# GpSimd's long splits, casts and subtractions issued in pieces: a two-layer perceiver block on eight cores

## The chip, the cores and the metric

The kernel runs on one Trainium2 chip, on all 8 of its cores, and each core works on its own 8 of the 64 batch entries; the cores don't talk to each other. The metric is the device time of one execution in microseconds (us), which is that of the slowest core. In the profile PE is TensorE's matrix product and PEld its loading of weights, DVE is the vector engine, ACT the scalar engine, POOL is GpSimd and SP the engine that issues most transfers.

## The reference

`x` is (64, 32, 256), and the context is (64, 257, 128). Six stages each add to `x` what they compute of its layer norm:

```python
x = x + L0_xattn(layernorm(x), ctx)   # 16 heads of 128, 8 key/value heads, masked softmax over 257 keys
x = x + L0_attn(layernorm(x))         # 32 query, 4 key/value heads of 64, rotary, causal over 32 tokens
x = x + L0_ffn(layernorm(x))          # 32 experts, 4 used per token, 256 -> 2*96 -> 256, SiLU gate
x = x + L1_xattn(layernorm(x), ctx)   # 16 heads of 128, queries and keys with an RMS norm
x = x + L1_attn(layernorm(x))         # 8-bit activations, ternary weights, rotary; then a SiLU FFN
x = x + L1_ffn(layernorm(x))          # weights looked up in a table of 16 values, 256 -> 688 -> 256
```

Everything is float32. Where products need more precision than TensorE's fast float32 form gives, the kernel splits each operand into its leading bits (`head`) and what is left (`rest = src - head`) and adds three products: head*head, head*rest, rest*head.

## The kernel before

A core has 256 tokens in two tiles of 128 rows (NT = 2). `build` (from L2765) makes stage objects, and `run` (L78) lets each engine go through the stages in one fixed order written out by hand; there is no planner. Engines wait on each other by semaphores only, so each engine's queue is strictly in order and work of different stages runs side by side.

What matters here is which work GpSimd has and what stands beside it:

- **First cross-attention** (`xattn_batches`, L556), eight batch entries one after another. Per entry TensorE makes the scores (L780) and the DVE takes their maxima (L637, from PSUM) and scales them (L639). ScalarE makes the exponentials (L724). The DVE then inverts the sums (L651), multiplies by a flag (L655) and scales the probabilities (L646). TensorE transposes them (L824) and multiplies by the context (L791, L793), and at the end of a tile projects (L804). Between these steps the DVE, ScalarE and GpSimd look up the weights of the last stage (`LookUp`, L233): GpSimd and ScalarE make pairs of table values (L348, L342), the DVE tests index bits (L330, L306) and picks by predicated copies (L364). In the same stretch GpSimd does `centre` (L601: the context less its last key, L607, in two instructions), `gpsimd_weights` (L973: the split of the next keys' weights, one cast and one subtraction of 2048 columns) and `Meanwhile.gpsimd` (L899: five subtractions of 1024 columns for the QKV weights, each behind a ScalarE cast).
- **Self-attention** (`self_attention`, L1051), beside which the squares of the keys are summed (`KeyNorms`, L908; DVE L1009). GpSimd subtracts the context's rests (`gpsimd_rests`, L957, two instructions), multiplies by sines (L1106, in 20 instructions of 256 columns and fewer) and then splits the first two groups of experts (`early_parts`, L1481: per group three casts and three subtractions of 768 columns). The DVE's rotation is L1128, L1135 and L1137.
- **Experts** (L1401): from the third group on, ScalarE casts, the DVE subtracts two of three parts and GpSimd the third (`gpsimd`, L1512).
- **Queries of the second cross-attention** (`l1x_queries`, L1818): per head TensorE (L1941), DVE copy (L1881), ScalarE square (L1920), TensorE (L1932); after every fourth head the DVE sums (L1894, L1897) and adds a constant to 8 columns (L1900). GpSimd meanwhile splits the up weights (`split_up`, L2060: a cast and a subtraction of 2048 columns) and then takes the roots (L1862).
- **Second cross-attention**: GpSimd splits the looked-up weights in 16 pieces of 268 columns (`BlockWeights.gpsimd`, L2069), a cast and a subtraction each. The change doesn't touch these.

`leading_bits` (L167) and `rest_of` (L172) are the cast and the subtraction; their instructions carry the lines 169 and 174 wherever they are called from.

Of the kernel before, what the change touches and what calls it, by code (L numbers as in the profile page):

```python
# [15 lines left out]
P = 128  # L16
CORES = 8
B, S, D = 64 // CORES, 32, 256
# [7 lines left out]
CD, CS = 128, 257  # L26
# [140 lines left out]
def leading_bits(eng, src, head):  # L167

    return eng.tensor_copy(head.bitcast(F32R), src)


def rest_of(eng, src, head, rest):  # L172

    return eng.tensor_tensor(rest.bitcast(F32R), src, head, ALU.subtract)  # L174


def split(eng, src, head, rest, sem, n):
# [44 lines left out]
def roots(pl, eng, layer):  # L222

    for t in range(NT):
        tile_root(pl, eng, layer, t)
# [330 lines left out]
def xattn_batches(pl, name, low, end, y_off, masked, normed=False, meanwhile=None, closing=None, tail=None):  # L556
# [44 lines left out]
    def centre(eng):  # L601


        eng.wait_ge(sm["ctx_in"], 32)
        for n in range(2):
            b = slice(n * B // 2, (n + 1) * B // 2)
            eng.tensor_tensor(ctxn[:, b, :, :], ctxn[:, b, :, :], lastb[:, b, None, :].to_broadcast([P, B // 2, 2, CD]),  # L607
                              ALU.subtract).then_inc(pl.centred, 1)

    def store_centred(eng):  # L610
        eng.wait_ge(pl.centred, 2)
# [228 lines left out]
class Meanwhile:  # L840
# [58 lines left out]
    def gpsimd(self, eng):  # L899
        for n in range(self.NW):  # L900
            if n == self.GPSIMD_PAIRS_BEFORE:
                self.look_up.gpsimd_pairs(eng, self.look_up.WHOLE)
            eng.wait_ge(self.heads, n + 1)
            head, rest, raw = self.piece(n)
            rest_of(eng, raw, head, rest).then_inc(self.rests, 1)


class KeyNorms:  # L908
# [48 lines left out]
    def gpsimd_rests(self, eng):  # L957
        pl, s = self.pl, self.s

        eng.memset(self.sums[:, self.NC - 1, :], 1.0).then_inc(s["ctx_rest"], 1)  # L960
        for n in range(2):
            c = slice(n * self.R // 2, (n + 1) * self.R // 2)
            eng.wait_ge(s["ctx_head"], n + 1)
            rest_of(eng, pl.ctxT[:, c], self.head[:, c], self.rest[:, c]).then_inc(s["ctx_rest"], 1)

    def scalar_heads(self, eng):
        pl, s = self.pl, self.s
# [5 lines left out]
    def gpsimd_weights(self, eng):  # L973
        s = self.s
        eng.wait_ge(s["wk_loaded"], 16)
        leading_bits(eng, self.wk_loaded[:, :], self.wk_head[:, :]).then_inc(s["wk_head"], 1)
        eng.wait_ge(s["wk_head"], 1)
        rest_of(eng, self.wk_loaded[:, :], self.wk_head[:, :], self.wk_rest[:, :]).then_inc(s["wk_rest"], 1)

    def keys(self, eng, n):  # L980
        c, a = divmod(n, self.QUADS)
# [419 lines left out]
class Experts:  # L1401
# [79 lines left out]
    def early_parts(self, eng):  # L1481

        s = self.s
        for j in range(2):
            head, rest, loaded = self.slots[j]
            eng.wait_ge(self.w_in[j], 16)
            for n in range(3):
                c = self.part(n)
                leading_bits(eng, loaded[:, c], head[:, c]).then_inc(s["w_head"], 1)
                eng.wait_ge(s["w_head"], 3 * j + n + 1)  # L1490
                rest_of(eng, loaded[:, c], head[:, c], rest[:, c]).then_inc(s["wd_rest" if n == 2 else "w_rest"], 1)

    def heads(self, eng, j, *parts):
        head, _, loaded = self.slots[j % self.SLOTS]
# [16 lines left out]

    def gpsimd(self, eng):  # L1512
        roots(self.pl, eng, 2)
        for j in range(2, self.GROUPS):
            self.rests(eng, j, 2)

# [481 lines left out]
class BlockWeights:  # L2000
# [59 lines left out]
    def split_up(self, eng):  # L2060
        pl, s = self.pl, self.s
        eng.wait_ge(self.down, Experts.UNITS)
        eng.memset(self.ones[:, :], 1.0).then_inc(s["split"], 1)
        eng.wait_ge(s["w_in"], 64)
        leading_bits(eng, self.up_loaded[:, :, :], pl.up[0][:, :, :]).then_inc(s["split"], 1)
        eng.wait_ge(s["split"], 2)
        rest_of(eng, self.up_loaded[:, :, :], pl.up[0][:, :, :], pl.up[1][:, :, :]).then_inc(s["split"], 1)

    def gpsimd(self, eng):  # L2069
        pl, s = self.pl, self.s  # L2070
# [800 lines left out]
```

## Time and profile before

| | |
|---|---|
| median of 3 runs (lowest, highest) | 523.18 us (514.13, 542.88) |
| the profiled execution: its time | 510.29 us |
| its span, slowest core (3) / fastest core (7) | 508.5 / 497.2 us |
| busy, share of the span: PE, PEld, DVE | 82%, 59%, 67% |
| ACT, POOL | 49%, 29% |
| GpSimd's instructions | 145 |
| chain that ended last, by engine: PE, DVE, ACT, issue | 45%, 34%, 8%, 8% |

Busy shares are means over stages with different limits. The time of an instruction runs from its start to its end and can hold a wait for something that is not a semaphore; only an unusually long instance shows that. The chain that ended last is followed back from the last instruction, at each step to what released it.

### The profile page before, as it was taken

The page shows a single profiled execution, that of the slowest core. Times are in us where ns is not written, and L with a number is a line of the kernel's source. Part 1 is how long each engine was busy: PE and PEld are TensorE (multiplying, and loading weights), DVE is VectorE, ACT ScalarE, POOL GpSimd, SP SyncE. Part 2 cuts the span into 40 slices and gives each one's busy share as a digit, 9 for nine tenths or more (in the row PEclk, how much of TensorE's full clock was granted, in tenths as well). Part 3 has the DMA queues.
Part 4 walks back from the last instruction along what each step waited for, and adds up shares of the span by engine and source line. Part 5 has one row for each costly group of instructions (what it writes and reads, how often), then busy time and mean ns, then how long its engine had stood idle before and what let it go on. Part 6 is the DMA issues. An engine that isn't in the chain of part 4 may idle for free.

```text
span 508.5 us, 6989 instructions; the slowest of 8 cores (497.2 to 508.5 us)
## 1 busy us (share of the span) xinstructions
PE 415.3 (82%) x2457; PEld 300.4 (59%) x2457; DVE 341.7 (67%) x749; ACT 249.8 (49%) x516; POOL 146.5 (29%) x145
## 2 busy tenths in 40 slices
PE   0699995996979989879879789987878998937676
PEld 0698442463747666566668779975534565715365
DVE  0898899698493969959755575526577854376452
ACT  0688563666274637624445445262476865121220
POOL 0454515346235046900001212016141332101000
PEclk9999798799798999989898999999997999956798
DMA  7992310000004005020039545090000000000000
GB/s 232 342 325 89 131 76 0 1 1 1 0 2 165 1 4 186 1 95 0 1 105 339 177 135 209 11 299 28 1 0 3 0 0 3 0 0 1 0 0 22
DMA packets 7026, 37.97 MB, mean 75 GB/s; under 512 B 2080, under 2 KB 2720, under 8 KB 4048
## 3 DMA queue, kind: packets, MB, share of 16 engines
q1 hardware_dynamic: 6704, 37.25, 21.4%
q8 instruction: 20, 0.33, 0.2%
q10 hardware_dynamic: 288, 0.27, 0.2%
q14 instruction: 14, 0.11, 0.1%
HBM read 36.21 MB, written 1.31 MB: 74 GB/s over the span
## 4 chain that ended last, share of the span: by engine, by line
PE 45%; DVE 34%; ACT 8%; issue 8%; DMA 4%; POOL 1%; DVEq 0%; SPq 0%; ACTq 0%; POOLq 0%
PE ps L201 6%; PE ps L804 5%; PE ps L203 5%; PE ps L202 5%; DVE lu_pair L364 5%; DVE kn_sums L1009 3%; DVE lut_weights L364 3%; PE ps L776 3%; DVE l0x_prob L646 3%; PE ps L1941 3%; PE ps L793 2%; DVE ex_h L1642 2%; DMA lu_index<-L_idx 2%; PE ps L791 2%; PE ps L1339 2%
## 5 line engine op out<-in xcount | busy, mean ns | idle before, releaser
L1001 ACT ACTIVATE kn_squares<-ps 128x512 f32<-128x512 f32 (+1 forms) x68 | 40.4, 598 | 26.6 <-PE ps L203 21.9
L1009 DVE TENSOR_REDUCE kn_sums<-kn_squares 128x4 f32<-128x512 f32 (+1 forms) x68 | 42.6, 675 | 9.6 <-ACT kn_squares L1001 9.6
L174 POOL TENSOR_TENSOR ex_rest<-ex_loaded,ex_head 128x768 fp32r<-128x768 f32 x12 | 22.3, 1859 | 46.9 <-ACT ex_head L1501 46.4
L219 POOL TENSOR_TENSOR rstd_all<-veps_all,minus_half 128x1 f32<-128x1 f32 x12 | 6.9, 574 | 95.2 <-DVE veps_all L213 95.1
L201 PE MATMUL ps<-kn_wk_head,kn_ctx_head 128*128 128x512 f32 (+1 forms) x68 | 30.2, 445 | 3.3 <-ACT kn_squares L1001 2.5
L348 POOL TENSOR_SCALAR lu_pair<-lu_low_bit,lu_difference,lu_table 128x536 f32<-128x536 int32 x18 | 21.1, 1178 | 32.3 <-DVE lu_pair L364 32.3
L780 PE MATMUL ps<-ctxT,QO 128*128 128x257 f32 x64 | 25.9, 492 | 3.8 <-ACT l0x_prob L724 3.8
L724 ACT ACTIVATE l0x_prob<-ps,l0x_nb 128x257 f32<-128x257 f32 x32 | 14.9, 472 | 26.1 <-DVE l0x_nb L639 26.1
L202 PE MATMUL ps<-kn_wk_rest,kn_ctx_head 128*128 128x512 f32 (+1 forms) x68 | 26.8, 394 | 0.0
L203 PE MATMUL ps<-kn_wk_head,kn_ctx_rest 128*128 128x512 f32 (+1 forms) x68 | 26.8, 394 | 0.0
L776 PE MATMUL ps<-ctxT,QO 128*128 128x257 f32 x64 | 23.5, 450 | 3.8 <-DVE l1x_mx L626 3.8
L1106 POOL TENSOR_TENSOR sa_rsin<-sa_qk,sin 128x256 f32<-128x256 f32 (+1 forms) x20 | 14.9, 776 | 35.1 <-ACT sa_qk L1237 35.1
L364 DVE COPY_PREDICATED lu_pair<-lu_bit,lu_pair 128x536 f32<-128x536 int32 x24 | 20.1, 839 | 5.6 <-ACT lu_pair L342 3.7
L201 PEld LDWEIGHTS ps<-kn_wk_head,kn_ctx_head 128*128 128x128 f32 (+1 forms) x68 | 12.3, 181 | 19.5 <-issue 9.8
L201 PE MATMUL ps<-ex_head,ex_xT_head 128*128 128x384 f32 x64 | 23.7, 370 | 0.0
L174 DVE TENSOR_TENSOR ex_hT_rest<-ps,ex_hT_head 128x384 fp32r<-128x384 f32 x16 | 8.9, 558 | 20.6 <-ACT ex_hT_head L1666 20.6
L203 PE MATMUL ps<-ex_head,ex_xT_rest 128*128 128x384 f32 x64 | 22.0, 343 | 0.0
L202 PE MATMUL ps<-ex_rest,ex_xT_head 128*128 128x384 f32 x64 | 22.0, 343 | 0.0
L342 ACT ACTIVATE lu_pair<-lu_low_bit,lu_table,lu_difference 128x536 f32<-128x536 int32 x24 | 19.5, 827 | 2.6 <-DVE lut_weights L364 2.6
L174 POOL TENSOR_TENSOR sa_wqkv_rest<-sa_wqkv_loaded,sa_wqkv_head 128x1024 fp32r<-128x1024 f32 x5 | 12.0, 2401 | 25.1 <-ACT sa_wqkv_head L884 25.1
L646 DVE TENSOR_SCALAR l0x_prob<-l0x_prob,l0x_rfl 128x256 f32<-128x256 f32 x32 | 18.7, 627 | 0.6
L724 ACT ACTIVATE l1x_prob<-l1x_prob,l1x_nb,rq 128x257 f32<-128x257 f32 x32 | 18.8, 590 | 0.5 <-DVE l1x_nb L629 0.5
(343 smaller groups left out, 1185.6 us busy)
## 6 DMA issues: line engine op xcount, KB each, us to landing
ex_loaded<-L_experts SPq DMA_DIRECT2D x8, 1152.0 KB, 7.3
sa_wqkv_loaded<-L_wqkvT SPq DMA_DIRECT2D x1, 2560.0 KB, 26.3
s_wo<-L_Wo SPq DMA_DIRECT2D x1, 2048.0 KB, 21.0
sa_wo<-L_woT SPq DMA_DIRECT2D x1, 2048.0 KB, 8.2
lw_wo<-L_Wo SPq DMA_DIRECT2D x1, 2048.0 KB, 18.8
l1q_wq<-L_WqT SPq DMA_DIRECT2D x1, 2048.0 KB, 7.5
s_wqT<-L_WqT SPq DMA_DIRECT2D x1, 1536.0 KB, 14.6
lu_index<-L_idx SPq DMA_DIRECT2D x1, 1340.0 KB, 23.7
```

Source lines behind the costliest of these rows:

```text
L174: return eng.tensor_tensor(rest.bitcast(F32R), src, head, ALU.subtract)
L201: eng.matmul(out, r[0][0], r[1][0], start=start, stop=False)
L202: eng.matmul(out, r[0][0], r[1][1], start=False, stop=False)
L203: return eng.matmul(out, r[0][1], r[1][0], start=False, stop=stop)
L364: eng.copy_predicated(self.value(c, to), self.bit_of(c, bit), self.value(c, other)).then_inc(self.chosen, 1)
L646: eng.tensor_scalar(prob[q][:, g, 0:CS - 1], prob[q][:, g, 0:CS - 1], factor[q][:, g:g + 1], None, ALU.mult).then_inc(sm["norm"], 1)
L724: eng.activation(prob[p][:, g, :], src, ACT.Exp, bias=nb[p][:, g:g + 1], scale=scale, accum_out=sums[p][:, g:g + 1]).then_inc(sm["exp"], 1)
L776: eng.matmul(ps[:, g % 2, 0:CS], q, ctxT, start=True, stop=True).then_inc(sm["scored"], 1)
L780: mm = eng.matmul(ps[:, g, 0:CS], q, ctxT, start=True, stop=not masked)
L804: mm = eng.matmul(ps[:, TL, D:2 * D], Y[t][:, h, :], Bw[:, h, :], start=(h == lo), stop=(h == hi - 1))
L1001: eng.activation(self.squares[n % self.RING][0:m, :], self.pl.ps[0:m, self.BANKS[n % 2], :], ACT.Square).then_inc(s["squared"], 1)
L1009: eng.tensor_reduce(self.sums[0:m, c, a * GQ:(a + 1) * GQ], self.squares[n % self.RING][0:m, :].rearrange("p (h d) -> p h d", h=GQ), AX.X, ...
```

## The change

In ten places one long GpSimd instruction becomes several that follow each other with no wait between them; only the last one sets the semaphore that the single one set. A new helper, `in_pieces`, cuts the last axis of its tiles. The pieces of a subtraction have 256 columns in all (257 in the context's rests), those of a cast 512 (384 in the experts' parts). The centring of the context becomes eight instructions of 256 columns, one for each batch entry. Altogether GpSimd has 77 more instructions. What is computed, the queues and the order on every engine stay as they were; the other engines' programs are untouched.

```diff
--- before.py
+++ after.py
@@ -172,6 +172,17 @@
 def rest_of(eng, src, head, rest):
 
     return eng.tensor_tensor(rest.bitcast(F32R), src, head, ALU.subtract)
+
+
+def in_pieces(step, eng, width, *tiles):
+
+
+
+    total = tiles[0].shape[-1]
+    for a in range(0, total, width):
+        c = slice(a, min(a + width, total))
+        last = step(eng, *(x[:, c] if len(x.shape) == 2 else x[:, :, c] for x in tiles))
+    return last
 
 
 def split(eng, src, head, rest, sem, n):
@@ -604,8 +615,9 @@
         eng.wait_ge(sm["ctx_in"], 32)
         for n in range(2):
             b = slice(n * B // 2, (n + 1) * B // 2)
-            eng.tensor_tensor(ctxn[:, b, :, :], ctxn[:, b, :, :], lastb[:, b, None, :].to_broadcast([P, B // 2, 2, CD]),
-                              ALU.subtract).then_inc(pl.centred, 1)
+            for i in range(b.start, b.stop):
+                last = eng.tensor_tensor(ctxn[:, i, :, :], ctxn[:, i, :, :], lastb[:, i, None, :].to_broadcast([P, 2, CD]), ALU.subtract)
+            last.then_inc(pl.centred, 1)
 
     def store_centred(eng):
         eng.wait_ge(pl.centred, 2)
@@ -902,7 +914,7 @@
                 self.look_up.gpsimd_pairs(eng, self.look_up.WHOLE)
             eng.wait_ge(self.heads, n + 1)
             head, rest, raw = self.piece(n)
-            rest_of(eng, raw, head, rest).then_inc(self.rests, 1)
+            in_pieces(rest_of, eng, 128, raw, head, rest).then_inc(self.rests, 1)
 
 
 class KeyNorms:
@@ -961,7 +973,7 @@
         for n in range(2):
             c = slice(n * self.R // 2, (n + 1) * self.R // 2)
             eng.wait_ge(s["ctx_head"], n + 1)
-            rest_of(eng, pl.ctxT[:, c], self.head[:, c], self.rest[:, c]).then_inc(s["ctx_rest"], 1)
+            in_pieces(rest_of, eng, CS, pl.ctxT[:, c], self.head[:, c], self.rest[:, c]).then_inc(s["ctx_rest"], 1)
 
     def scalar_heads(self, eng):
         pl, s = self.pl, self.s
@@ -973,9 +985,9 @@
     def gpsimd_weights(self, eng):
         s = self.s
         eng.wait_ge(s["wk_loaded"], 16)
-        leading_bits(eng, self.wk_loaded[:, :], self.wk_head[:, :]).then_inc(s["wk_head"], 1)
+        in_pieces(leading_bits, eng, 512, self.wk_loaded[:, :], self.wk_head[:, :]).then_inc(s["wk_head"], 1)
         eng.wait_ge(s["wk_head"], 1)
-        rest_of(eng, self.wk_loaded[:, :], self.wk_head[:, :], self.wk_rest[:, :]).then_inc(s["wk_rest"], 1)
+        in_pieces(rest_of, eng, 256, self.wk_loaded[:, :], self.wk_head[:, :], self.wk_rest[:, :]).then_inc(s["wk_rest"], 1)
 
     def keys(self, eng, n):
         c, a = divmod(n, self.QUADS)
@@ -1486,9 +1498,9 @@
             eng.wait_ge(self.w_in[j], 16)
             for n in range(3):
                 c = self.part(n)
-                leading_bits(eng, loaded[:, c], head[:, c]).then_inc(s["w_head"], 1)
+                in_pieces(leading_bits, eng, 384, loaded[:, c], head[:, c]).then_inc(s["w_head"], 1)
                 eng.wait_ge(s["w_head"], 3 * j + n + 1)
-                rest_of(eng, loaded[:, c], head[:, c], rest[:, c]).then_inc(s["wd_rest" if n == 2 else "w_rest"], 1)
+                in_pieces(rest_of, eng, 256, loaded[:, c], head[:, c], rest[:, c]).then_inc(s["wd_rest" if n == 2 else "w_rest"], 1)
 
     def heads(self, eng, j, *parts):
         head, _, loaded = self.slots[j % self.SLOTS]
@@ -1511,8 +1523,11 @@
 
     def gpsimd(self, eng):
         roots(self.pl, eng, 2)
+        c = self.part(2)
         for j in range(2, self.GROUPS):
-            self.rests(eng, j, 2)
+            head, rest, loaded = self.slots[j % self.SLOTS]
+            eng.wait_ge(self.s["w_head"], 3 * j + 3)
+            in_pieces(rest_of, eng, 256, loaded[:, c], head[:, c], rest[:, c]).then_inc(self.s["wd_rest"], 1)
 
 
 
@@ -2062,9 +2077,9 @@
         eng.wait_ge(self.down, Experts.UNITS)
         eng.memset(self.ones[:, :], 1.0).then_inc(s["split"], 1)
         eng.wait_ge(s["w_in"], 64)
-        leading_bits(eng, self.up_loaded[:, :, :], pl.up[0][:, :, :]).then_inc(s["split"], 1)
+        in_pieces(leading_bits, eng, 256, self.up_loaded[:, :, :], pl.up[0][:, :, :]).then_inc(s["split"], 1)
         eng.wait_ge(s["split"], 2)
-        rest_of(eng, self.up_loaded[:, :, :], pl.up[0][:, :, :], pl.up[1][:, :, :]).then_inc(s["split"], 1)
+        in_pieces(rest_of, eng, 128, self.up_loaded[:, :, :], pl.up[0][:, :, :], pl.up[1][:, :, :]).then_inc(s["split"], 1)
 
     def gpsimd(self, eng):
         pl, s = self.pl, self.s
```

## Rows read from the trace of the kernel before

**Rows 1.** Cores: span in us, mean granted TensorE clock.

```profile
core 1: 507.4 us, clock 0.919
...
core 3: 508.5 us, clock 0.926
core 4: 507.5 us, clock 0.909
```

**Rows 2.** Busy time 54 to 124 us, core 3: each engine, PEclk, DMA share, GB/s.

```profile
54.00:124.00 70.00, 57.88 (x207) 31.23 (x205) 60.23 (x126) 43.69 (x104) 29.51 (x16) 0.88 0.07 26
```

**Rows 3.** Chain that ended last, 54 to 140 us: shares by line.

```profile
by line: DVE l0x_prob L646 16.4%; PE ps L804 14.7%; DVE lu_pair L364 8.3%; DVE l0x_mx L637 7.6%; DVE lut_weights L364 6.4%; issue 5.5%; ACT lu_pair L342 5.2%; DVE lu_bit L330 4.9%; PE ps L780 4.8%; DVE l0x_rfl L655 4.8%; PE ps L793 3.3%; AC
```

**Rows 4.** DVE, cross-attention: ns min/median/max, or start us, us, instruction.

```profile
L646 DVE TENSOR_SCALAR l0x_prob<-l0x_prob,l0x_rfl x32: 343/353/4674, 54.5 to 121.5; 128x256 f32<-128x256 f32 x32
L655 DVE TENSOR_SCALAR l0x_rfl<-l0x_rinv,any_valid x16: 228/229/1666, 54.3 to 121.0; 128x2 f32<-128x2 f32 x16
...
L330 DVE TENSOR_SCALAR lu_bit<-lu_index x18: 419/426/2586, 18.1 to 84.8; 128x536 int32<-128x536 int32 x18
...
L364 DVE COPY_PREDICATED lu_pair<-lu_bit,lu_pair x24: 754/766/1220, 20.3 to 103.5; 128x536 f32<-128x536 int32 x24
...
79.23 4.94 DVE L646 TENSOR_SCALAR l0x_prob<-l0x_prob,l0x_rfl 128x256 f32<-128x256 f32 x2
...
98.48 2.65 DVE L646 TENSOR_SCALAR l0x_prob<-l0x_prob,l0x_rfl 128x256 f32<-128x256 f32 x2
...
117.35 2.54 DVE L364 COPY_PREDICATED lut_weights<-lu_late_bit,lu_pair 128x536 f32<-128x536 uint8 x1
...
121.23 2.71 DVE L646 TENSOR_SCALAR l0x_prob<-l0x_prob,l0x_rfl 128x256 f32<-128x256 f32 x2
```

**Rows 5.** Timeline of POOL, and TensorE's first product that reads the context (tile view).

```profile
57.69 4.93 POOL L607 TENSOR_TENSOR l0x_ctx<-l0x_ctx,l0x_last_key 128x1024 f32<-128x1024 f32 x2 [4.74 <-DMA l0x_last_key<-ctx_last]
...
79.26 4.50 POOL L174 TENSOR_TENSOR kn_wk_rest<-kn_wk_loaded,kn_wk_head 128x2048 fp32r<-128x2048 f32 x1
...
L791 PE MATMUL ps<-l0x_pT,l0x_ctx x16: 592/667/1221, 64.3 to 125.7; 128*128 128x512 f32 x16
```

**Rows 6.** DVE, rotation in the self-attention: ns min/median/max; timeline.

```profile
L1135 DVE TENSOR_TENSOR sa_rot<-sa_rot,sa_rsin x2: 2277/2744/3210, 168.3 to 203.2; 128x2048 f32<-128x2048 f32 x2
...
L1137 DVE TENSOR_TENSOR sa_kd<-sa_rot,sa_rsin x4: 412/727/2053, 170.5 to 207.3; 128x256 f32<-128x256 f32 x4
...
206.34 3.02 DVE L1137 TENSOR_TENSOR sa_kd<-sa_rot,sa_rsin 128x256 f32<-128x256 f32 x2
```

**Rows 7.** L1900 on cores 3, 1 and 4; core 3's chain, 340 to 350 us.

```profile
L1900 DVE TENSOR_SCALAR l1q_qs<-l1q_qs x4: 174/176/3455, 344.8 to 368.3; 128x8 f32<-128x8 f32 x4
...
L1900 DVE TENSOR_SCALAR l1q_qs<-l1q_qs x4: 175/176/1449, 344.7 to 366.2; 128x8 f32<-128x8 f32 x4
...
L1900 DVE TENSOR_SCALAR l1q_qs<-l1q_qs x4: 174/175/2406, 346.0 to 368.4; 128x8 f32<-128x8 f32 x4
...
345.29 2.88 issue
```

**Rows 8.** POOL's groups by shape: busy us, mean ns, idle before.

```profile
L174 POOL TENSOR_TENSOR lf_rest<-lut_weights,lf_head 128x268 fp32r<-128x268 f32 x16 | 12.0, 752 | 1.3
...
L174 POOL TENSOR_TENSOR kn_wk_rest<-kn_wk_loaded,kn_wk_head 128x2048 fp32r<-128x2048 f32 x1 | 4.5, 4497 | 0.1
...
L169 POOL CAST kn_wk_head<-kn_wk_loaded 128x2048 fp32r<-128x2048 f32 x1 | 1.9, 1942 | 0.0
```

**Rows 9.** POOL and DVE at 190 us: timeline, and L1160's ns min/median/max.

```profile
189.88 0.73 POOL L1106 TENSOR_TENSOR sa_rsin<-sa_qk,sin 128x256 f32<-128x256 f32 x1
...
L1160 DVE TENSOR_TENSOR sa_sc<-sa_sc,sa_rinv x2: 1225/1462/1699, 190.0 to 231.9; 128x1024 f32<-128x1024 f32 x2
...
190.58 1.71 POOL L1106 TENSOR_TENSOR sa_rsin<-sa_qk,sin 128x256 f32<-128x256 f32 x1
```

**Rows 10.** Chain that ended last, 120 to 130 us: start us, us, what.

```profile
123.99 0.45 PE ps L824 x2
```

## The prediction

> **What bounds the kernel now.** I read the cores first, then the chain of work that ended last, then that chain stage by stage beside what GpSimd did in the same microseconds. The cores lie close together: core 3 is the slowest and cores 1 and 4 end 1 us before it [rows 1], so a gain counts only where all three have it. The stage that matters is the first cross-attention, 54 to 124 us. The vector engine (DVE) is busy for 60.2 of these 70 us [rows 2], and the chain from 54 to 140 us goes mostly through it: the scaling of the probabilities (L646) and the predicated copies of the look-up (L364) lead [rows 3]. GpSimd (POOL) is busy for less than half of that time and is not the bound. But the DVE's busy time holds waits. One scaling takes 4.67 us where the median is 0.35, a 2-column product (L655) 1.67 against 0.23, a bit test 2.59 against 0.42 [rows 4]. Each of these lies under one long GpSimd instruction: the 4.67 us one begins 0.03 us before the 4.50 us subtraction of the key weights and ends 0.15 us after it [rows 4, 5]. So a GpSimd instruction shuts out a DVE instruction that needs the same access, until just before its end. The reader is to see in these rows that the DVE is not slow there; it is held.
>
> What it loses on the chain in this stage, each from the longest or merged row less the normal one: bit test 2.17; L655 1.44; L646 4.32; copy 1.22 - 0.77 = 0.45; pairs of L646 at 98.5 and 121.2 (normal pair: 2 x 0.35 less 0.08 of overlap = 0.62) 2.03 and 2.09; copy at 117.4: 2.54 - 0.77 = 1.77. Sum 14.3 us [rows 4]. Later: the rotation L1135 0.93 and its pair L1137 3.02 - 0.75 (two of 0.41, overlapping) = 2.27 [rows 6]; and in the query stage L1900 3.28 on core 3, 1.27 on core 1, 2.23 on core 4, which shows as 2.88 us of idle issue in core 3's chain [rows 7]. The naive view is that pieces give all of this back. They don't, and the rest of this text is about how much.
>
> **What a piece costs.** A two-input subtraction of 2048 columns takes 4.497 us and one of 268 columns 0.752 [rows 8]: 2.10 ns a column and 0.19 us fixed. 256 columns then take 0.73, which is what L1106 takes for 256 [rows 9]. The next one starts 0.03 us before the end of the one before (190.58 against 190.61), so the pitch is 0.70. A cast of 2048 takes 1.942 [rows 8]; with the same 0.19 fixed, one of 512 takes 0.63 and one of 384 0.52.
> How long is the DVE held by one? The L646 above ends, less its own 0.35, at 83.55; the GpSimd instruction ends at 83.76 [rows 4, 5]. So it is held for all but the last 0.2 us: 0.53 for a 256-column subtraction, 0.43 for a 512-column cast, 0.33 for a 384-column one. Between two back-to-back GpSimd instructions a waiting DVE instruction does get in: L1160, begun at 190.00 under one of them, takes 0.47 more than its 1.23, and the GpSimd instruction that follows takes 1.71 in place of 0.73, since it waits in its turn [rows 9]. Hence the model of the sum: turn and turn about, one DVE instruction per piece. The held time is not made smaller: 8 x 0.53 = 4.2 us for the key weights' subtraction, against 4.3 in one. It is only dealt out, and what is saved is what falls beside DVE work that doesn't need the access (reductions of PSUM such as L637, reciprocals) or beside an idle DVE.
>
> The Trainium skill's page "SBUF — State Buffer", section "Who interferes with whom", puts it harder: GpSimd and such a DVE instruction share one port pair, and whichever issues first has it for the whole instruction. By that, a piece would hold 0.73 and not 0.53, and pieces would cost more than the whole did; that is the third rival below. The row with 0.2 us at the end left free speaks against it.
>
> **Part by part, on core 3.**
> Key weights (cast in 4, subtraction in 8): the DVE work from 77 us on is dense (L655, two L646, three bit tests, two maxima, copies), so nearly every piece meets one: 4 x 0.43 + 8 x 0.53 = 6.0, less two maxima that cover a piece each (1.1) and 0.2 for reciprocals: 4.7 against 1.44 + 4.32 = 5.76. Gain 1.1. Lower bound of the loss: one half piece for each of the two stalls, 0.6; upper: 6.0.
> QKV weights (5 x 4 pieces). At 98.5 and 117.4 the DVE's next work is L646, L655, L646 without a break, so four pieces cost 4 x 0.53 = 2.1 less the start, about 1.9, against 2.03 and 1.77: gain 0. At 121.2 the delayed L646 is the last that TensorE waits for (L824 starts at 123.99, 0.05 us after it) [rows 4, 10], so only one piece counts: 2.09 - 0.53 = 1.55. The copy of 1.22 us: gain 0.2. Bounds as above, 0.3 to 2.1 per stall.
> Centring of the context (2 instructions into 8), 57.69 to 62.62 [rows 5]: at 60.0 three pieces are done, five left, 5 x 0.53 less 0.2 = 2.45 against 2.17: a loss of 0.3. Its result is late by the 6 added fixed parts and by the DVE instructions let in, until about 64.5; the first product that reads it starts at 64.3 [rows 5], on TensorE, which is not the chain there: 0 here, 0.3 if it is. The look-up's pairs queued behind it on GpSimd are as late.
> First stage together: 1.1 + 1.55 + 0.2 - 0.3 = 2.5.
> Context rests (2 into 8) at 124 to 130 us: the DVE copies held there are not on the chain, TensorE is (project, then keys). 0.
> Experts' first two groups (6 casts into 12, 6 subtractions into 18): the rotation waits for 0.3 (half a piece) and not 0.93; the pair L1137 for one subtraction piece and one cast piece, 0.86 and not 2.27. Gain 0.6 + 1.4 = 2.0. GpSimd itself ends some 2.5 us later; TensorE reads these weights only after the second tile's attention is through.
> Experts' third parts (6 into 18): 3 x 0.70 = 2.1 against 1.9; nothing is seen to wait for them, and the DVE's own work there reads PSUM. If that cover were gone, 0.2 each. 0.
> Up weights (cast in 4, subtraction in 8): L1900 is alone, an arrival at a random moment; 0.3 left, 0.53 at most. Gain 3.0 on core 3, 1.0 on core 1, 1.9 on core 4. The end of the split is 1.7 us later; only the roots L1862 queue behind it, and the first to want them is the next cross-attention.
>
> Sum: core 3 508.5 - 7.5 = 501.0; core 1 507.4 - 5.5 = 501.9; core 4 507.5 - 6.4 = 501.1. Core 1 becomes the slowest. The profiled execution took 510.3, 1.8 around its span: 503.7, -1.3%. The three runs shown lie at 514 to 543 with a median of 523.2, all above the profiled one; I forecast the same ratio on the median: 516.4. On the profiled run's own footing it would be 504.
>
> **Rivals.**
> 1. Dealt out for nothing on the chain: what DVE gains is taken by TensorE and ScalarE close behind it. For: TensorE is busy for 57.9 of the 70 us [rows 2], and part of this stage's chain already runs through ScalarE and TensorE [rows 3]. Only the query stage's stall remains as a gain, 1.0 on core 1, and one us elsewhere: 507.4 - 2.0 = 505.4, 507.2 with the 1.8 around it, 520 on the median.
> 2. The DVE gets through. If it takes several instructions per gap, or its short ones slip in, each stall shrinks to half a piece: first stage 14.3 - 7 x 0.3 = 12.2, rotation 3.2 - 0.9 = 2.3, core 1's L1900 1.0: 507.4 - 15.5 = 491.9, 493.7 in all, -3.2%, 506 on the median. For: the sizes. Against: L1160's row, where GpSimd took its turn after a single one [rows 9].
> 3. Slower. A piece holds for its whole length, 0.73 (casts 0.63, 0.52). Place: 57 to 124 us. Key weights 8.4 less 1.4 covered = 7.0 (+1.2); centring 5 x 0.73 (+1.5); the two dense QKV stalls 2.9 each (+0.9, +1.1); the last -1.4, the copy +0.3; and the centred context is ready at 65.2, 0.9 after TensorE wants it: +4.5. Against it the rotation -1.1 and on core 1 L1900 -0.9: 507.4 + 2.5 = 509.9, 511.7 in all, +0.3%, 524.6. It decides once the DVE loses over 16.3 us in this stage (14.3 and the 2.0 won back later).
>
> **Numbers.** Forecast 0.52, rival 1 0.16, rival 2 0.18, rival 3 0.14. Faster by over 2% (what a measurement can tell from no change) takes rival 2 and the upper tail of the forecast: 0.22. Slower by over 2% needs rival 3 and more waits behind it: 0.05. Within: 0.73. The range takes in the forecast on the profiled run's footing (503.7, which also holds most of rival 2) and on the median's, and rivals 1 and 3 up to 526: 503 to 527.
>
> **What would show it.** L646's longest falls from 4.67 to about 0.9, but many more of its 32 are above 0.35; GpSimd pieces show 0.7 where alone and 1.0 to 1.5 where they let a DVE instruction in; DVE busy from 54 to 124 us falls by 2 to 3 us and not by 12; L1900 stays under 0.75 on every core, and the 2.88 us of issue is gone. I am wrong if several DVE instructions fit between pieces (rival 2), or if a DVE instruction waits over 0.6 for a 256-column piece (rival 3).

## The result, and the profile after

The changed kernel took 508.23 us in the median of 6 runs (503.99 to 511.55), the kernel before 517.51 in the median of 6 beside it; the ratio is 0.9875 with a 95% interval of 0.9838 to 0.9913. It is faster, by less than 2%. A second measurement gave 0.9833 (0.9785 to 0.9881), a third 0.9981 (0.9948 to 1.0015). In some executions a pair of cores or a die is granted a clock of about 0.88 in place of 0.92 and ends some 10 us later, so beside each ratio below stands the **mean span of undisturbed dies**: the mean over those dies on which all four cores had a clock of 0.90 or more, good to about 0.5 us.

The spans of the profiled execution, against [rows 1]:

```profile
core 1: 502.2 us, clock 0.918
...
core 3: 503.5 us, clock 0.912
core 4: 494.9 us, clock 0.921
core 5: 503.5 us, clock 0.922
```

Core 3 went from 508.5 to 503.5. The first cross-attention, 54 to 124 us on core 3, as [rows 2]:

```profile
54.00:124.00 70.00, 61.43 (x207) 33.62 (x207) 58.21 (x126) 44.19 (x102) 38.58 (x46) 0.82 0.04 18
```

The DVE's busy time fell from 60.2 to 58.2 us, GpSimd's rose from 29.5 to 38.6. The chain that ended last, 54 to 140 us, against [rows 3], and then its pieces from 120 us on, in both kernels (start us, us, what). First the changed kernel:

```profile
by line: PE ps L816 14.2%; PE ps L792 11.8%; PE ps L805 8.1%; PE ps L803 7.1%; issue 6.2%; PE ps L836 5.4%; DVE l0x_mx L649 5.0%; DVE l0x_prob L658 4.9%; PE ps L795 4.0%; DVE lut_weights L375 3.6%; ACT lu_pair L353 3.4%; DVE lu_pair L375 3.
...
118.94 2.07 PE ps L805 x2
121.01 1.72 PE ps L836 x8
122.73 0.02 issue
122.75 0.61 ACT l0x_pT L715
123.36 0.14 issue
123.49 2.05 PE ps L803 x2
```

The same stretch of the chain before, ahead of the row in [rows 10]:

```profile
121.26 0.23 issue
121.50 2.45 DVE l0x_prob L646
123.94 0.04 issue
```

L646, the scaling of the probabilities, is L658 now. It made up 16.4% of this chain and makes up 4.9%; the 2.45 us that one of them held the chain at 121.5 us are gone, and TensorE leads.

How the engines now take turns shows in the timeline of the key weights' split, the DVE first, then POOL (start us, us, instruction; x3 are three in a row):

```profile
79.82 2.60 DVE L341 TENSOR_SCALAR lu_bit<-lu_index 128x536 int32<-128x536 int32 x3
82.33 0.68 DVE L649 TENSOR_REDUCE l0x_mx<-ps 128x2 f32<-128x514 f32 x1
83.05 0.65 DVE L651 TENSOR_SCALAR l0x_nb<-l0x_mx 128x2 f32<-128x2 f32 x1
```

```profile
79.08 1.28 POOL L169 CAST kn_wk_head<-kn_wk_loaded 128x512 fp32r<-128x512 f32 x2
80.45 4.18 POOL L174 TENSOR_TENSOR kn_wk_rest<-kn_wk_loaded,kn_wk_head 128x256 fp32r<-128x256 f32 x5
```

Three bit tests of 0.42 each [rows 4] take 2.60: each is held by one piece, the first by a cast piece, the other two by a subtraction piece for 0.54 each. The maximum L649, which reads PSUM, takes its usual 0.68 beside a piece. The tiny L651 (2 columns) takes 0.65 in place of 0.17. Five subtractions take 4.18 where five pitches of 0.70 would be 3.5: GpSimd waits in its turn. The longest L658 of this stage is now 0.82 us, and 14 of its 32 lie above 0.40 (4 before):

```profile
L658 DVE TENSOR_SCALAR l0x_prob<-l0x_prob,l0x_rfl x32: 342/354/821, 53.6 to 119.0; 128x256 f32<-128x256 f32 x32
```

I measure what the DVE loses as the time of each of its instructions over the shortest of the same shape and names, where it is over 0.06 us. From 54 to 124 us, mean of the eight cores (in the table below, of those with a clock of 0.90 or more), that was 19.3 us in 13 held instructions before (1.44 each) and is 13.7 us in 34.5 now (0.40 each).

### The profile page after: what moved, and what is told of

Its sections match the earlier page's. It is cut to its first block, busy times and chain, and to the rows that moved or that the text cites. A ratio compares the mean times of both kernels' runs of the same rounds, so it can differ in the third digit from the quotient of the medians.

```text
span 503.5 us, 7066 instructions; the slowest of 8 cores (494.9 to 503.5 us)
## 1 busy us (share of the span) xinstructions
PE 415.9 (83%) x2457; PEld 302.8 (60%) x2457; DVE 330.0 (66%) x749; ACT 249.7 (50%) x516; POOL 162.6 (32%) x222
## 4 chain that ended last, share of the span: by engine, by line
PE 58%; DVE 22%; ACT 8%; issue 6%; DMA 4%; POOL 2%; SPq 0%; DVEq 0%; ACTq 0%; POOLq 0%
PE ps L212 7%; PE ps L214 6%; PE ps L213 6%; PE ps L816 5%; PE ps L788 3%; PE ps L805 3%; PE ps L1956 3%; PE ps L551 3%; DVE kn_sums L1021 3%; PE ps L803 3%; DMA lu_index<-L_idx 2%; DVE ex_h L1657 2%; PE ps L1351 2%; PE ps L836 2%; PE ps L543 2%
## 5 line engine op out<-in xcount | busy, mean ns | idle before, releaser
L1021 DVE TENSOR_REDUCE kn_sums<-kn_squares 128x4 f32<-128x512 f32 (+1 forms) x68 | 42.6, 676 | 10.3 <-ACT kn_squares L1013 10.3
L174 POOL TENSOR_TENSOR ex_rest<-ex_loaded,ex_head 128x256 fp32r<-128x256 f32 x36 | 25.7, 743 | 42.6 <-ACT ex_head L1513 42.1
L788 PE MATMUL ps<-ctxT,QO 128*128 128x257 f32 x64 | 22.4, 432 | 3.7 <-DVE l1x_mx L638 3.7
L792 PE MATMUL ps<-ctxT,QO 128*128 128x257 f32 x64 | 22.3, 431 | 3.5 <-ACT l0x_prob L736 3.4
L174 POOL TENSOR_TENSOR sa_wqkv_rest<-sa_wqkv_loaded,sa_wqkv_head 128x256 fp32r<-128x256 f32 x20 | 16.3, 844 | 18.1 <-ACT sa_wqkv_head L896 18.1
L676 DVE TENSOR_TENSOR x_sb<-ps,x_sb 128x256 f32<-128x256 f32 x6 | 2.5, 425 | 28.1 <-PE ps L816 28.1
L1647 ACT ACTIVATE ex_sg<-ps 128x384 f32<-128x384 f32 x16 | 7.8, 492 | 24.7 <-PE ps L214 24.7
## 6 DMA issues: line engine op xcount, KB each, us to landing
s_wo<-L_Wo SPq DMA_DIRECT2D x1, 2048.0 KB, 19.3
lw_wo<-L_Wo SPq DMA_DIRECT2D x1, 2048.0 KB, 15.2
```

The source lines that it names most:

```text
L788: eng.matmul(ps[:, g % 2, 0:CS], q, ctxT, start=True, stop=True).then_inc(sm["scored"], 1)
L792: mm = eng.matmul(ps[:, g, 0:CS], q, ctxT, start=True, stop=not masked)
L1021: eng.tensor_reduce(self.sums[0:m, c, a * GQ:(a + 1) * GQ], self.squares[n % self.RING][0:m, :].rearrange("p (h d) -> p h d", h=GQ), AX.X, ...
```

## The experiments

Twelve kernels ran in three groups of four, each group on one chip with its own runs of the kernel before: `again`, `stage1`, `experts`, `up`; `half`, `double`, `nowork`, `move`; `half2`, `halfmove`, `quarter`, `again2`. The ratios of `half`, `double`, `nowork` and `move` rest on two executions of the kernel each and those of `half2` and `quarter` on three, so the mean spans are the better measure. In the table the **stage** is the time from the first score product (L780) to the last product with the context (L791, L793), mean of the cores whose clock was 0.90 or more, less that of `before`, `experts` and `up`, whose first stage is the same (79.7 us). The granted clock inside the stage differs from core to core and was higher where the stage was shorter; which of the two brings the other isn't shown. So a second number gives the difference at a clock of 0.88, from a line fitted through all of them (0.43 us of stage per 0.01 of clock), good to 0.4 us for the changed kernel, 0.5 for half width and 0.7 to 1 for the others.

| kernel | ratio (95%) | undisturbed dies, less before | DVE loss, 54-124 us | stage; at clock 0.88 |
|---|---|---|---|---|
| before | 1 | (505.9, 505.9, 505.0) | 19.3 | 0 |
| again | 0.9833 (0.9785-0.9881) | -7.1 | 13.8 | -5.0; -3.7 (with the first measurement, again2, stage1) |
| again2 | 0.9981 (0.9948-1.0015) | -6.0 | 13.6 | |
| stage1 | 0.9873 (0.9839-0.9908) | -6.5 | 13.7 | |
| experts | 1.0016 (0.9975-1.0056) | +0.2 | 19.4 | 0 |
| up | 0.9968 (0.9928-1.0008) | -0.5 | 19.0 | 0 |
| half | 0.9861 (0.9783-0.9939) | -10.3 | 7.6 | -8.7; -6.0 (both) |
| half2 | 0.9840 (0.9785-0.9894) | -9.0 | 7.4 | |
| double | 1.0017 (0.9966-1.0068) | -3.9 | 16.4 | -3.3; -1.7 |
| nowork | 0.9691 (0.9625-0.9756) | -12.9 | 3.7 | -10.8; -7.4 |
| move | 0.9785 (0.9729-0.9840) | -9.4 | 12.9 | -6.2; -4.0 |
| halfmove | none | -8.1 | 8.0 | -7.6; -5.2 |
| quarter | 0.9857 (0.9833-0.9880) | -4.8 | 6.0 | -6.4; -3.4 |

The same question stands behind the mean spans: the undisturbed dies had a mean clock of 0.924 in `again`, 0.927 in `half` and 0.931 in `nowork`, against 0.916 to 0.918 in the kernel before. A line through the spans and clocks of all these dies (3.2 us per 0.01) leaves at equal clock, each good to 0.3 to 0.5 us: 4.9 us for the changed kernel (its three measurements together), 3.7 for `stage1`, 0.5 for `up`, -0.1 for `experts`, 6.6 for half width, 2.6 for `double`, 4.9 for `move`, 5.5 for `halfmove`, 2.6 for `quarter` and 8.1 for `nowork`. So the gain is not one of the clock alone; some 2 of the 7 us come together with a higher clock, and whether the change brings that clock isn't shown.

### The whole change again, and each part alone

`again` and `again2` are the changed kernel itself. In `stage1` only the centring, the key weights and the QKV weights go in pieces, in `experts` only the experts' casts and subtractions, in `up` only the up weights. The edit is that the other sites get their whole width back, here in `experts` and `up`:

```diff
-            in_pieces(rest_of, eng, 128, raw, head, rest).then_inc(self.rests, 1)
+            in_pieces(rest_of, eng, 512, raw, head, rest).then_inc(self.rests, 1)
```

> The changed kernel once more, as the measure for the three parts beside it. Turns theory (a long GpSimd instruction holds a DVE instruction that wants the same access; in pieces one DVE instruction gets in between two of them): ratio to before 0.985 to 0.990, DVE waits of 54 to 124 us 13 to 15 us per core against 19 before. Rival, the gain is one of TensorE's granted clock and not of the waits: the ratio moves with the clock of the execution and falls on either side of 0.99.

> Only the first cross-attention's parts in pieces (centring, key weights, QKV weights), the rest long as before. Turns theory: the stage ends 3 to 4 us earlier in the mean of the cores, as in the changed kernel, and that is over half of the whole gain: ratio 0.991 to 0.995. Rival, the gain comes from the later stages and the first only moves waits about (the prediction's third rival): 0.998 to 1.003. Rival, TensorE and ScalarE take it back behind the stage: stage 3 to 4 us shorter, ratio above 0.997.

> Only the experts' casts and subtractions in pieces. Turns theory: the rotation of the second tile (L1147 and L1149 of this file) waits for some 1.3 us and not for 3.2; the self-attention 1 to 2 us shorter, ratio 0.996 to 0.999. Rival, the wait is hidden by TensorE's key products: ratio 1.000 with the same shorter waits.

> Only the split of the up weights in pieces. Turns theory: the addition to 8 columns waits 0.5 us at most on every core; the query stage is shorter on just those cores on which it met the long subtraction, by its wait (0 to 3.7 us, 1.1 in the mean); ratio 0.996 to 1.000. Rival, the stage has slack: no core's query stage is shorter.

The first stage alone gives 0.9873, nearly the whole effect and more than the 0.991 to 0.995 expected; the experts nothing, as the rival in their expectation has it; the up weights half a microsecond of mean span. The parts add up: -6.5, +0.2 and -0.5 make -6.8 against the -7.1 of the whole. (`again`'s ratio, 0.9833, lies just past the 0.985 to 0.990 expected. `again2`'s, 0.9981, is outside its 0.983 to 0.988 and far from the other two of the same kernel, while its mean span isn't: four of the five executions that it counts have cores at 0.86 to 0.89.)

**Why the experts' pieces give nothing.** The DVE's waits did shrink as forecast. On core 3 (L1135 is L1147 now, L1137 is L1149), against [rows 6]:

```profile
203.27 2.73 DVE L1147 TENSOR_TENSOR sa_rot<-sa_rot,sa_rsin 128x2048 f32<-128x2048 f32 x1
205.92 1.60 DVE L1149 TENSOR_TENSOR sa_kd<-sa_rot,sa_rsin 128x256 f32<-128x256 f32 x2
```

3.21 became 2.73, and the pair of 3.02 became 1.60: 1.9 us. But TensorE, which transposes what is rotated, was elsewhere. Its timeline before, from the key products in its queue to the transposes (start us, us, instruction, [idle before]), and then that of the changed kernel:

```profile
200.27 0.50 PE L201 MATMUL ps<-kn_wk_head,kn_ctx_head 128*128 128x512 f32 x1
...
212.25 1.04 PE L1329 MATMUL ps<-ident,sa_rot 128*128 128x128 f32 x8
213.59 0.66 PE L1329 MATMUL ps<-ident,sa_rot 128*128 128x128 f32 x4 [0.30 <-ACT sa_qT L1247]
214.76 0.66 PE L1329 MATMUL ps<-ident,sa_rot 128*128 128x128 f32 x4 [0.52 <-DVE sa_qT L1143]
215.25 0.60 PE L1329 MATMUL ps<-ident,sa_kd 128*128 128x128 f32 x4
```

```profile
200.34 0.50 PE L212 MATMUL ps<-kn_wk_head,kn_ctx_head 128*128 128x512 f32 x1
...
212.14 1.03 PE L1341 MATMUL ps<-ident,sa_rot 128*128 128x128 f32 x8
213.48 1.14 PE L1341 MATMUL ps<-ident,sa_rot 128*128 128x128 f32 x8 [0.30 <-ACT sa_qT L1259]
214.82 0.66 PE L1341 MATMUL ps<-ident,sa_kd 128*128 128x128 f32 x4 [0.21 <-ACT sa_qT L1259]
```

TensorE works through its key products until 212.1 or 212.3 in both, and only then asks for the rotation, which was done at 209.4 or 207.5. From the first key product shown to the end of the last transpose it is 15.58 us before and 15.14 after: 0.4 us, and not 2.0. In the mean of eight cores, counted from the last product of the first stage, the rotation of `experts` ends 1.7 us earlier than where it is whole, and the self-attention's output 0.3.

**The up weights.** L1900 (now L1915) has lost its long instances, on core 3 as in [rows 7] and on core 5, where the longest of all cores in this execution is (in `again` one took 0.78, on core 7):

```profile
L1915 DVE TENSOR_SCALAR l1q_qs<-l1q_qs x4: 175/176/393, 342.7 to 363.4; 128x8 f32<-128x8 f32 x4
...
L1915 DVE TENSOR_SCALAR l1q_qs<-l1q_qs x4: 174/176/686, 343.0 to 363.7; 128x8 f32<-128x8 f32 x4
```

In `up` and in the changed kernel the query stage is shorter by 0.8 us on core 1, 2.8 on core 3, 1.8 on core 4, 3.3 on core 6 and 0 on the other four; these are the cores that met the stall before. The mean is 1.1. Half of it, 0.5, is left in the mean span, within its error.

### The size of a piece

`half` and `half2` have pieces half as wide in all places, `double` twice as wide:

```diff
-        in_pieces(rest_of, eng, 256, self.wk_loaded[:, :], self.wk_head[:, :], self.wk_rest[:, :]).then_inc(s["wk_rest"], 1)
+        in_pieces(rest_of, eng, 128, self.wk_loaded[:, :], self.wk_head[:, :], self.wk_rest[:, :]).then_inc(s["wk_rest"], 1)
```

> All GpSimd pieces half as wide as in the changed kernel (128-column subtractions, 256-column casts, 192 for the experts' casts; context rests and centring too). Turn and turn about, a piece holding the DVE for all but its last 0.2 us: a 256-column subtraction of 0.73 becomes two of about 0.46, each of which holds for 0.26. A single critical DVE instruction then loses 0.26 at most in place of 0.53, but in the dense stretches the pieces are all met: the sum held falls only by the parts left free, 16 x 0.26 = 4.2 us for the key weights' subtraction as before. GpSimd gains 8 fixed parts of 0.19 = 1.5 us there. DVE loss from 54 to 124 us: 11 to 14 us (changed kernel 13.7). Time: 0 to 2 us under the changed kernel, ratio against before 0.98 to 0.988. If the DVE gets several instructions through per gap (rival 2), the loss falls to under 8 us and the time by 4 us more. If the piece holds for its whole length (rival 3), the loss rises to over 15 us and the time with it by 1 to 2 us.

> All pieces twice as wide (512-column subtractions, 1024-column casts; experts' casts whole at 768, rests 384; centring in 4 instructions). By turn and turn about the held sum of a dense stretch stays what it is, and each isolated stall becomes 1.06 in place of 0.53: DVE loss from 54 to 124 us 14.5 to 17 us, between the changed kernel's 13.7 and before's 19.3; time 1 to 3 us over the changed kernel, ratio against before 0.985 to 0.993. If only the number of pieces mattered (fixed parts against the share let through), the ratio would be as good as the changed kernel's, 0.983.

> The kernel with all pieces half as wide, once more, beside the changed kernel on the same chip. In its first trace the vector engine lost 7.6 us from 54 to 124 us (changed kernel 13.7, kernel before 19.3), in as many held instructions as the changed kernel (35), each held for 0.21 in place of 0.40 us. If that loss is on the path, the time is 2.5 to 5 us under that of the changed kernel beside it, ratio against before 0.974 to 0.981. If TensorE's clock takes it back in the stages behind, it is within 1.5 us of the changed kernel, ratio 0.981 to 0.987.

`double` behaves as turn and turn about says: 16.4 us lost, and a mean span 4 us under before and 3 over that of `again`, which ran on another chip. (Its ratio of two executions, 1.0017, is outside the 0.985 to 0.993 expected and doesn't show that gain.) `half` does not: 7.6 us, below the 11 to 14 of that theory and inside what the rival asked for, under 8. (Where an instruction's shortest instance is taken over all runs and not over its own core's, half width loses 8.5 us in 39 instructions and the changed kernel 13.9 in 35: still far below 11, no longer under 8.) The instructions held are as many as in the changed kernel (35), but each is held for half as long. In the key weights' subtraction, mean of the cores: whole, 1 held for 4.33; 512 columns, 4.0 held for 1.08 each; 256 columns, 6.0 of 8 for 0.46; 128 columns, 5.8 of 16 for 0.19; 64 columns (`quarter`, below), 6.0 of 32 for 0.12. So it is still one DVE instruction a turn, but **the number of turns is set by the DVE's instructions that need the access, not by the number of pieces**. The timeline of `half` on core 3, the same bit tests (here beside cast pieces of 256 columns) and after them two scalings:

```profile
77.70 1.72 DVE L341 TENSOR_SCALAR lu_bit<-lu_index 128x536 int32<-128x536 int32 x3
...
82.95 0.96 DVE L659 TENSOR_SCALAR l0x_prob<-l0x_prob,l0x_rfl 128x256 f32<-128x256 f32 x2
```

The three bit tests take 1.72 and not 2.60, each held for 0.21. Thirteen subtraction pieces of 128 columns went by from 80.1 to 86.4 us. Six held a DVE instruction (a narrow bit test, a predicated copy and four scalings, for 0.15 to 0.29 us each); the others passed beside maxima, reciprocals, an instruction already under way or an idle DVE.

The time followed: 9 to 10 us under before in the mean span, 3 under the changed kernel beside it, of which 1.7 are left at equal clock. The ratio of `half2`, 0.984, is above what I expected (0.974 to 0.981), on the chip where `again2` came to 0.998; beside each other the two differ by 0.014.

### What the contention costs in all

`nowork` leaves out the first stage's subtractions on GpSimd but for 4 columns each; the context isn't centred, and the products use the leading part in place of the rest.

```diff
-            in_pieces(rest_of, eng, 128, raw, head, rest).then_inc(self.rests, 1)
+            rest_of(eng, raw[:, 0:1, 0:4], head[:, 0:1, 0:4], rest[:, 0:1, 0:4]).then_inc(self.rests, 1)
```

> The first stage's GpSimd work is left out almost wholly: centring, the key weights' subtraction and the QKV weights' subtractions shrink to 4 columns each, the context isn't centred and the products take the leading part twice in place of the rest, so the output is not the reference's; TensorE's, ScalarE's and the vector engine's own work is the same. This gives the whole price of contention in this stage. If the DVE's losses are on the path of the end (my sum: 14.3 us before, of which pieces give back the smaller part), the DVE's loss from 54 to 124 us falls to 2 to 4 us and the stage ends 8 to 11 us before that of the changed kernel's predecessor, 4 to 7 before the changed kernel's: ratio against before 0.970 to 0.980. If TensorE and ScalarE take over at once (rival 1), the stage ends no more than 2 us before the changed kernel's: ratio 0.979 to 0.983.

The loss fell to 3.7 us, the stage by 10.8 (7.4 at equal clock) and the mean span by 12.9; the ratio of 0.969 lies just past the range expected. So the loss is on the path, and a TensorE that takes all of it back (rival 1) is excluded for this stage. Of the 15.6 us of DVE loss taken away 7.4 to 10.8 show in the stage, 0.5 to 0.7 per us; for the change it is 3.7 to 5.0 of 5.6.

### Where the pieces stand

`move` is the changed kernel with the key weights' split behind the second QKV subtraction, `halfmove` the same with pieces half as wide, and `quarter` has the first stage's pieces a quarter as wide:

```diff
+            if n == 2:
+                keys_weights(eng)
             eng.wait_ge(self.heads, n + 1)
```

> The changed kernel with the key weights' cast and subtraction moved in GpSimd's queue from behind the centring to behind the second of the five QKV subtractions, so that their 12 pieces run at some 98 to 115 us in place of 77 to 84. The key weights are first read by the key product behind the stage. If every loss of the DVE counts on the path of the end alike, nothing is gained: the same 12 pieces meet the same DVE instructions elsewhere, within 0.5 us of the changed kernel. If what counts is where the path runs through the DVE, the stage ends 1 to 3 us earlier (the changed kernel loses 3.8 us there on core 3): ratio against before 0.977 to 0.983. Against it: the QKV subtractions behind the moved work are some 9 us later, and the last would end near 126 us in place of 121; if the project product waits for it, it is 1 to 3 us slower.

> Pieces half as wide and the key weights' split behind the second QKV subtraction, both. Candidate for the best. The vector engine's loss stays near 7.6 us, and 1 to 2 us of it move from where the path runs through that engine to where it doesn't: 0 to 2 us under the half-width kernel, ratio against before 0.970 to 0.980. Against it: at half width the key weights' loss is already down to about 2 us, so little is left to move, and GpSimd, busy for 50 of the 70 us, has less slack for the order: if the context's subtractions end later than the project product, the keys start late and it is 1 us slower than half width alone.

> In the first stage the pieces are a quarter of the changed kernel's (64 columns a subtraction, 128 a cast, 64 in the centring); later stages as at half width. A held instruction loses 0.1 to 0.15 us, so the vector engine's loss falls to about 5 us. But each piece keeps its fixed part: GpSimd took 29.5 us of the 70 before, 39 to 41 in the changed kernel, 50 at half width, and 62 to 68 here, full. If GpSimd becomes the bound, the QKV subtractions and behind them the context's end at 130 to 140 us, the key products start late and it is 2 to 6 us slower than at half width: ratio against before 0.980 to 0.992. If only the vector engine's loss counts, it is 1 to 2 us faster than half width: 0.970 to 0.977.

`move` has 2.3 us less of mean span than `again` (ratio 0.9785), though the DVE loses hardly less (12.9 us against 13.7). But the changed kernel ran on another chip, the stage itself is only 0.3 to 1.2 us shorter, and at equal clock nothing of the 2.3 is left (4.9 us under before, both). So it isn't shown that it counts where a loss stands. `halfmove` did not add to `half`. `quarter` lost what `half` had won: GpSimd is not full (54.6 of 70 us on core 3), but two of its jobs are late. The first is the centring. In `quarter`, on core 5, TensorE's waits from 60 to 72 us (us in total, times, longest):

```profile
PE ps L805 <- POOL l0x_ctx L621: 8.0, 1, 8.0
```

The centring (L621 there) ends at 66.6 to 68.7 us on cores 4 to 7, and the first product with the context starts 0.1 us behind it on each. In the changed kernel it ended 0.1 to 4.5 us ahead of that product, with one core at 0.1 (core 5, where TensorE waits 2.5 us for it), and in `half` five of eight cores already have only 0.1. With this the stage is 2.3 us longer than at half width.

The second job is the context's rests, and here the DVE is the one that waits. They run until 131.8 to 133.7 us on these four cores of `quarter`, and the DVE's next layer norm (L241, normally 0.41 us) falls under them. It isn't let in after one piece but held until the whole row of pieces has ended. The same happens on cores 2, 4 and 6 of `halfmove`; in `half` the layer norm comes 0.7 us or more behind the last piece on every core. Core 2 of `halfmove`, the DVE and POOL:

```profile
126.38 2.46 DVE L241 TENSOR_SCALAR sa_xn<-x_sb,mv_all,rstd_all 128x256 f32<-128x256 f32 x1
```

```profile
121.94 6.76 POOL L174 TENSOR_TENSOR kn_ctx_rest<-ctxT,kn_ctx_head 128x129 fp32r<-128x129 f32 x16
```

The DVE's queue is late from there on, and TensorE waits longer in front of the QKV products. Its waits from 126 to 190 us, core 5 of `quarter` and then core 7 of `half2`:

```profile
PE ps L212 <- DVE sa_xT_rest L174: 3.4, 1, 3.4
```

```profile
PE ps L212 <- DVE sa_xT_rest L174: 2.1, 1, 2.1
```

These products begin 15.2 to 15.5 us behind the projection on the four cores of `quarter` and 16.0, 14.6 and 16.0 on cores 2, 4 and 6 of `halfmove`; on every other core of the kernel before, the changed kernel and half width it is 14.0. With the longer stage that makes some 3.7 of the 4.2 us that `quarter` lies above `half2`, and most of the 0.9 of `halfmove`. So the smaller pieces are bounded by what another engine waits for directly, and by how late GpSimd's queue runs, before GpSimd is full. The expectation for `quarter` (the context's end at 130 to 140 us, 2 to 6 us slower) held in size; but the keys' products weren't late, the QKV products behind them were.

Being passed over by many pieces turned up inside the first stage too, on two cores of `halfmove` and two of `quarter`. `halfmove`, core 0, DVE and then POOL:

```profile
117.83 3.88 DVE L375 COPY_PREDICATED lut_weights<-lu_late_bit,lu_pair 128x536 f32<-128x536 uint8 x1
```

```profile
117.73 3.35 POOL L174 TENSOR_TENSOR sa_wqkv_rest<-sa_wqkv_loaded,sa_wqkv_head 128x128 fp32r<-128x128 f32 x8
```

A predicated copy of 0.76 us takes 3.88, under eight pieces of which none let it in: they follow each other at 0.41 us, their undisturbed pitch. On core 2 of `quarter` one took 4.17. These four cores had a clock under 0.89 in that execution and don't count in the table. But the layer norm above was passed over by four and five pieces on cores with 0.93, so a lowered clock is not needed for it. What lets a held instruction in there and not here stays open.

## Where the prediction was right and where it was not, point by point

The forecast was a ratio of -1.3%, 503.7 us on the profiled run's own footing; measured were -1.25%, -1.7% and, in a third measurement, -0.2%, and the profiled execution took 505.4. The size came out right partly by luck: the first stage's term was too small, the rotation's and L1900's too large. And the range, 503 to 527, held rivals 1 and 3 as well, so a time inside it decides nothing between them; the experiments do. The forecast on the median, 516.4, stood on the 523.2 of three runs, which came to 517.5 when measured again.

- **Held, not slow; one DVE instruction per piece.** Right at 256 columns: the three bit tests in 2.60, the longest L658 at 0.82 (forecast about 0.9), GpSimd's pieces from 0.71 to 1.32 (forecast 0.7 to 1.5), the DVE's busy time down by 2.0 us (forecast 2 to 3). What I drew from it, that "the held time is not made smaller", is wrong. `half` refutes it with 7.6 us.
- **First stage, 2.5 us: mis-sized; the stage gained 5.0, or 3.7 at equal clock.** The number of pieces met was right, 6 of 8 in the key weights' subtraction, but each held the DVE for 0.46 in the mean and not 0.53, and each cast piece for 0.31 and not 0.43. The 0.53 is right for a DVE instruction that comes near a piece's beginning (0.54 for the bit tests); others come later in the piece and lose less (0.27 to 0.49 in this split on core 3). The key weights' loss fell from 5.77 to 3.97 (gain 1.8, forecast 1.1) and the QKV weights' from 8.64 to 6.30 (2.3, forecast 1.75). The centring's fell from 2.98 to 2.26, where I forecast a loss of 0.3. Its lateness, put at 0, cost TensorE a wait of 2.5 us on core 5.
- **Context rests, 0.** Their loss of 3.4 us went to nothing, but also in `stage1`, where they are whole: the DVE's work was through before they began. Nothing is seen on the path: the projection ends 8.0 us behind the last product on every core with a clock of 1.00 there, before and after, and 9.6 to 10.2 us on those at 0.74 to 0.78. With smaller pieces the term is no longer 0, as `halfmove` and `quarter` show.
- **Rotation, 2.0 us: wrong.** The waits fell by 1.9 us, but they stood beside TensorE's key products, a cover I didn't look for: the profile's chain ran through L1135 and L1137, and TensorE's own timeline, without a gap of over 0.24 us to 212 us, says that it didn't need them yet. The term was 0.4.
- **Experts' third parts, 0.** Nothing in `experts` speaks against it (+0.2 in all).
- **L1900.** 3.0, 1.0 and 1.9 us forecast on cores 3, 1 and 4; 2.8, 0.8 and 1.8 measured. As other cores end last in other executions, its mean of 1.1 us over the cores is what counts, and 0.5 of it was left.
- **The sum by cores** was 501.0, 501.9, 501.1 for cores 3, 1, 4 and came to 503.5, 502.2, 494.9. Much of the scatter is TensorE's clock. The second cross-attention, in which the change does nothing, in the kernel before on core 7 and in the changed kernel on cores 5 and 4:

```profile
356.90:419.50 62.60, 55.64 (x226) 32.24 (x226) 43.49 (x153) 43.86 (x121) 21.46 (x35) 1.00 0.00 1
```

```profile
363.30:425.90 62.60, 55.65 (x226) 32.26 (x226) 43.48 (x153) 43.94 (x121) 21.45 (x35) 1.00 0.00 1
...
351.80:419.60 67.80, 62.67 (x226) 35.39 (x226) 44.18 (x153) 44.36 (x122) 21.43 (x35) 0.87 0.00 1
```

  At a granted clock of 1.00 both take 62.60 us, at 0.87 it is 67.80. The profiled execution before had a mean clock of 0.96 here and the one after 0.92, which makes 1.6 us against the change that are none of its doing.
- **Rival 1** (taken back by TensorE) holds for the rotation, not for the first stage. **Rival 2** (each stall half a piece, 12.2 us in this stage) asked for more than `nowork` gave without the work itself (7.4 to 10.8). **Rival 3** (slower, a piece holds for 0.73): the held time is 0.46 in the mean and, in the first stage of the changed kernel's three traces, 0.58 at most. The Trainium skill's page "SBUF — State Buffer", section "Who interferes with whom", has the pair of ports taken for the whole instruction; the 0.54 of 0.73 us for a DVE instruction that comes near a piece's beginning is the measurement that decides against a whole-length hold. That only one of the two gets through at a time is what the trace shows in both directions.

## What to carry to other kernels

Where two engines shut each other out, cut the long instructions of the one that isn't the bound, to about the length of the other's own short instructions (here 0.45 us beside 0.35), and leave whole, or do early, what a third engine waits for directly. Price the gain by counting the other engine's instructions that need the access in that stretch, times the held time of a piece; and before a shortened wait is counted, look at the timeline of the engine that reads its result, not only at the chain. Half the width was worth another 3 us of mean span here, 1.7 at equal clock. How small the pieces may be is set by a job that a third engine waits for directly, and by a long row of small pieces that may pass a waiting instruction over. Half width with the centring at 256 columns is the version these runs point to; it wasn't run.

## What the runs showed of the hardware that was not expected

- Back-to-back GpSimd subtractions of 256 columns (0.73 us) hold a DVE instruction for 0.46 us in the mean, for 0.54 where DVE instructions follow each other without a break; of 128 columns (0.45) for 0.19 in the mean. It isn't the whole instruction.
- The held DVE instruction may be tiny: a 2-column one took 0.65 in place of 0.17 us. Reductions from PSUM kept their 0.68.
- A DVE instruction can be passed over by many small pieces in a row: a layer norm by four and five pieces of 129 columns on cores at a clock of 0.93 (1.91 and 2.46 us in place of 0.41), a predicated copy by eight and more on cores under 0.89 (3.88 and 4.17 us in place of 0.76). In the three traces of the changed kernel no piece of 256 columns did it.
- TensorE's granted clock lay between 0.86 and 1.00 in one and the same stage of different cores of one execution; at 0.87 that stage took 67.80 us and at 1.00 62.60.
